# An adjacency kernel in split fp32: fewer VectorE steps in the second sweep, its steps placed for engines further ahead, and first loads in halves

## What was changed

- The variance plus epsilon is no longer made by a VectorE step of its own (`variance` is gone): ScalarE takes the square root straight from the variance with epsilon as bias, and the correction step adds epsilon itself.
- The copy of `dcur` into `dinv` is gone, `dinv` is written directly.
- Row blocks 0 and 7 (`WHOLE`) need no stored part in sweep 2: ScalarE copies their sums out of PSUM, in place of VectorE's copy or add. The bank that holds block 7's sum stays in use for that (`ah2_bank`), and rows 2 and 4 use an MLP bank.
- The add of `bm` for block 7 moves into turn 7.
- `LAGS`, `TAIL_LAGS`, `LAST_ACT` and `LAST_DVE` are set for ScalarE and VectorE about ten units ahead of TensorE; the positions of TensorE's steps (`LAST_PE`) stay.
- The first two units of `adj` are loaded and split in halves; the first blocks of x are loaded whole, both from ScalarE's queue. The row sums of turn 0 come a little later (`TURN0_LAG`).

```diff
-AH2 = {0: 0, 1: 1, 2: 2, 3: 0, 7: 1, 5: 1, 6: 0, 4: 2}
+AH2 = {0: 0, 1: 1, 2: 2, 3: 0, 7: 3, 5: 1, 6: 0, 4: 2}
...
 LAGS = [
-    (3, 2, 8, 9, 10, 11, 12, 14, 15, 15, 16, 18, 19, 21),
-    (4, 3, 9, 10, 11, 12, 13, 15, 15, 16, 18, 18, 19, 21),
-    (4, 3, 8, 8, 9, 10, 11, 13, 14, 15, 18, 19, 19, 23),
-    (4, 4, 8, 9, 10, 11, 14, 16, 17, 18, 19, 22, 22, 24),
-    (4, 4, 9, 11, 12, 13, 14, 15, 15, 16, 17, 18, 19, 21),
-    (4, 4, 8, 12, 13, 13, 16, 18, 19, 21, 21, 21, 22, 24),
-    (4, 4, 9, 11, 13, 15, 15, 16, 17, 17, 20, 20, 23, 23),
-    (1, 1, 6, 8, 12, 13, 11, 12, 13, 16, 18, 18, 21, 22),
+    (11, 3, 14, 14, 16, 16, 18, 18, 19, 20, 21, 22, 24),
+    (11, 3, 14, 15, 16, 17, 19, 18, 19, 20, 21, 22, 24),
+    (11, 3, 14, 15, 16, 17, 18, 18, 18, 20, 21, 22, 24),
+    (11, 4, 14, 16, 16, 17, 18, 18, 18, 19, 20, 21, 23),
+    (10, 3, 13, 14, 15, 16, 17, 17, 18, 19, 20, 21, 22),
+    (8, 3, 11, 12, 13, 14, 15, 15, 16, 17, 18, 19, 20),
+    (7, 2, 10, 11, 12, 13, 14, 14, 15, 16, 17, 18, 19),
+    (2, 2, 7, 9, 13, 14, 13, 14, 17, 19, 19, 22, 23),
 ]
...
 TAIL_NAMES = ("aggregate", "relu", "add", "stats", "sqrt", "root", "norm")
 TAIL_LAGS = [
-    (6, 9, 13, 14, 13, 15, 16),
-    (13, 13, 15, 20, 21, 22, 22),
+    (8, 10, 16, 20, 23, 22, 23),
+    (11, 11, 21, 22, 25, 24, 26),
 ]
...
-LAST_ACT = {"sums": 5, "relu0": 9, "degree_sqrt": 9, "relu1": 10, "relu2": 10, "sqrt": 14}
-LAST_DVE = {"bm": 8, "degree_value": 9, "degree": 10, "add": 11, "stats": 12, "moments": 13, "invert": 14, "newton": 15,
-            "norm": 16, "high": 17, "low": 18}
+LAST_ACT = {"sums": 8, "relu0": 11, "degree_sqrt": 12, "relu1": 13, "relu2": 15, "sqrt": 20}
+LAST_DVE = {"degree_value": 10, "degree": 13, "add": 17, "stats": 17, "moments": 18, "invert": 20, "newton": 20,
+            "norm": 21, "high": 21, "low": 22}
...
+FIRST = 2
...
+                if n < FIRST:
+                    for h in range(2):
+                        c = slice(h * BLOCK, (h + 1) * BLOCK)
+                        sp.dma_start(slot(n)[:, c], adj[source][:, c]).then_inc(s_a0[n][h], 16)
+                else:
+                    sp.dma_start(slot(n), adj[source]).then_inc(s_raw[n % RAW_SLOTS], 16)
...
-            act.dma_start(piece(res, 0, 0), x1[0][:, :HALF]).then_inc(s_x0[0][0], 16)
-            act.dma_start(piece(part, 0, 0), x2[0][:, :HALF]).then_inc(s_x0[1][0], 16)
+            act.dma_start(cols(res, 0), x1[0]).then_inc(s_x0[0], 16)
+            act.dma_start(cols(part, 0), x2[0]).then_inc(s_x0[1], 16)
...
+            def deviation(q, moments, count):
+                act.wait_ge(moments, count)
+                nc.scalar.activation(root[q][:, JT:2 * JT], meanvar[q][:, 1:2 * JT:2], ACT.Sqrt,
+                                     bias=eps_all[:, :]).then_inc(s_sqrt[q], 1)
+
+            def copy_aggregate(p, i):
+                act.wait_ge(s_used, NA + LAST[p] + 1)
+                if p >= 2:
+                    act.wait_ge(s_z, p - 1)
+                nc.scalar.activation(hid[p % 2][:, :], ah2_bank[AH2[i]][:, :], ACT.Copy).then_inc(s_copied, 1)
...
-            def variance(s, base, q=0):
-                dve.wait_ge(s, base + 3)
-                nc.vector.tensor_scalar(value[q], meanvar[q][:, 1:2 * JT:2], LN_EPS, None, ALU.add)\
-                  .then_inc(s_root[q], 1)
...
-                if i == 0:
-                    nc.vector.tensor_copy(hid[p % 2][:, :], ah2_bank[AH2[i]][:, :]).then_inc(s_agg, 1)
-                else:
-                    dve.wait_ge(s_part, i)
-                    nc.vector.tensor_tensor(hid[p % 2][:, :], ah2_bank[AH2[i]][:, :], cols(part, i),
-                                            ALU.add).then_inc(s_agg, 1)
+                dve.wait_ge(s_part, i)
+                nc.vector.tensor_tensor(hid[p % 2][:, :], ah2_bank[AH2[i]][:, :], cols(part, i), ALU.add)\
+                  .then_inc(s_agg, 1)
```

More of the change, by code:

```diff
@@ L52 @@
 assert all(j is None or LAST_OF[j] < FIRST_OF[i] for i, j in BEFORE2.items())
-STEP_NAMES = ("aggregate", "out", "relu", "add", "stats", "moments", "value", "sqrt", "recip", "square", "fix", "rstd",
-              "shift", "norm")
+STEP_NAMES = ("aggregate", "out", "relu", "add", "stats", "moments", "sqrt", "recip", "square", "fix", "rstd", "shift",
+              "norm")
 LAGS = [
[8 rows of a table removed]
[8 rows of a table added]
 ]
@@ L81 @@
 assert all(STEP_AT[p]["norm"] <= STEP_AT[p + 1]["norm"] for p in range(NB - 2))
+assert all(STEP_AT[p]["recip"] <= STEP_AT[p + 2]["moments"] for p in range(NB - 3))
+WHOLE = (0, NB - 1)
+ADDED = [i for i in ROWS2 if i not in WHOLE]
+COPIED = [i for i in ROWS2 if i in WHOLE]
 N7 = (NB - 1) * UPB
@@ L109 @@
 AT2 = {k: n for n, (kind, k) in enumerate(STREAM) if kind == "sweep2"}
-ROWACC_LAG = {k: min(4, 1 + k // 4) if k < UPB else max(0, 4 - (k - UPB) // 2) for k in range(N1)}
+TURN0_LAG = (1, 1, 2, 2, 2, 2, 2, 2, 3, 3, 3, 3, 4, 4, 4, 4)
+ROWACC_LAG = {k: TURN0_LAG[k] if k < UPB else max(0, 4 - (k - UPB) // 2) for k in range(N1)}
 ROWACC_AFTER = {}
@@ L150 @@
 LN2_STEPS = 4
-TAIL_STEPS = 9
-ROOT_STEPS = 4
+TAIL_STEPS = 8
 HALF = BLOCK // 2
@@ L192, in build @@
         root = [sb(f"root{q}", [P, 3 * JT]) for q in range(2)]
-        dcur = sb("dcur", [P, JT])
+        eps_all = sb("eps_all", [P, 1])
         tail_stats = wts[:, 0:JT * 6]
         tail_meanvar = wts[:, JT * 6:JT * 8]
-        tail_root = wts[:, JT * 8:JT * 12]
-        tail_value, tail_sroot, tail_fix, tail_rstd = [[tail_root[:, o + 2 * half:o + 2 * half + 2] for half in range(2)]
-                                                       for o in range(0, 4 * JT, JT)]
+        tail_root = wts[:, JT * 8:JT * 11]
+        tail_sroot, tail_fix, tail_rstd = [[tail_root[:, o + 2 * half:o + 2 * half + 2] for half in range(2)]
+                                           for o in range(0, 3 * JT, JT)]
+        tail_var = [tail_meanvar[:, half * JT + 1:(half + 1) * JT:2] for half in range(2)]
         rowsum = [part[:, 0:BLOCK] if g == 0 else rowacc[:, 0:BLOCK] for g in range(NB)]
@@ L215, in build @@
         mix_bank = bank("mix")
-        ah2_bank = [sum_bank[0][0], ah_bank, sum_bank[1][0]]
+        ah2_bank = [sum_bank[0][0], sum_bank[1][0], mlp_bank[0], ah_bank]
         z_bank = [sum_bank[0][1], sum_bank[1][1]]
-        s_x0 = [[sem(f"x{br}_first_loaded{h}") for h in range(2)] for br in range(2)]
-        s_a0 = [sem(f"raw_first_loaded{h}") for h in range(2)]
+        s_x0 = [sem(f"x{br}_first_loaded") for br in range(2)]
+        s_a0 = [[sem(f"raw{n}_first_loaded{h}") for h in range(2)] for n in range(FIRST)]
         s_x = [sem(f"x_loaded{k}") for k in range(NB)]
@@ L245, in build @@
         s_agg = sem("agg_ready")
+        s_copied = sem("agg_copied")
         s_z = sem("z_done")
@@ L263, in end_root, with root_count, aggregated @@
             return (2 * NB, 0)[p % 2] + p // 2, p % 2
+        def root_count(call, q=0):
+            if q == 1:
+                return 3 * call
+            turns = min(call, 2 * NB)
+            return turns // 2 * 7 + turns % 2 * 4 + 3 * (call - turns)
+        def aggregated(i):
+            return (s_copied, COPIED.index(i) + 1) if i in WHOLE else (s_agg, ADDED.index(i) + 1)
         def slot(n):
@@ L282, in loads @@
         def loads(n):
-            return 16 * (n // RAW_SLOTS + (n % RAW_SLOTS > 0))
+            return 16 * (n // RAW_SLOTS + (n % RAW_SLOTS >= FIRST))
         def split_count(n):
-            return n + 2
+            return n + 1 + FIRST
         def acc_count(k):
@@ L314, in load_x @@
                 sp.dma_start(cols(part, k), x2[k]).then_inc(s_x[k], 16)
[L316 to L320, removed]
             for n, (kind, k) in enumerate(STREAM):
-                if n == 0:
-                    continue
                 if kind == "turn":
@@ L352, in _ @@
             pool.memset(hid[0][:, :], 0.0).then_inc(s_ones, 1)
+            pool.memset(eps_all[:, :], LN_EPS).then_inc(s_ones, 1)
             pool.wait_ge(s_deg, 1)
@@ L437, in tail_sqrt @@
             def tail_sqrt(half):
-                act.wait_ge(s_tail[half], 4)
-                nc.scalar.activation(tail_sroot[half], tail_value[half], ACT.Sqrt).then_inc(s_tail_sqrt[half], 1)
+                act.wait_ge(s_tail[half], 3)
+                nc.scalar.activation(tail_sroot[half], tail_var[half], ACT.Sqrt, bias=eps_all[:, :]).then_inc(s_tail_sqrt[half], 1)
             x_high_first(0, 0)
-            high_first(0)
+            high_first(0, 0)
             x_high_first(1, 0)
-            high_first(1)
+            high_first(0, 1)
             x_high_first(0, 1)
             x_high_first(1, 1)
+            high_first(1, 0)
+            high_first(1, 1)
             for g in range(NB):
@@ L449, in _ @@
                     k = g * UPB + v
-                    if k > 0:
+                    if k >= FIRST:
                         high1(k)
@@ L460, in _ @@
                             act.wait_ge(s_gain, 1)
+                            act.wait_ge(s_ones, 2)
                         continue
@@ L474, in _ @@
```

(107 more changed lines are left out.)

27 lines of the change are left out of this document (12 added, 15 removed).

## What the kernel has to compute

```python
def conv(x, a, eps, W, b):
    ax = a @ x
    h = ax + (1.0 + eps[0]) * ax
    for i in range(3):
        h = relu(h @ W[i].T + b[i])
    return h
out1, out2 = conv(x, adj, eps1, W1, b1), conv(x2, adj, eps2, W2, b2)
x = layernorm(x + concatenate((out1, out2), axis=1) @ Wm.T + bm)

d = sum(adj, axis=1) ** (-0.5)
x = layernorm(x + relu((d[:, None] * adj * d[None, :]) @ x @ W))
```

## Where the time went without the edit

| what | before |
|---|---|
| time, median of 3 | 603.83 us (603.67 to 604.01) |
| profiled execution's own time | 603.75 us |
| its span | 602.0 us |
| TensorE matmul, busy | 589.5 us (98%) |
| VectorE, busy | 507.5 us (84%) |
| ScalarE, busy | 297.4 us (49%) |
| DMA | 112.29 MB, mean 187 GB/s |
| chain of waits, by engine | PE 81%, DVE 11%, issue 3%, DMA 2% |

### Its profile

One profiled execution on the slowest core, in us unless ns is written; L12 is line 12 of the kernel. 1 busy time (PEld: TensorE's weight loads), 2 busy tenths in 40 slices (PEclk: granted clock), 3 DMA queues, 4 the chain that ended last, 5 costly groups with the idle time before them and its releaser, 6 DMA issues.

```text
span 602.0 us, 7453 instructions
## 1 busy us (share of the span) xinstructions
PE 589.5 (98%) x2710; PEld 486.0 (81%) x2710; DVE 507.5 (84%) x825; ACT 297.4 (49%) x402; POOL 10.9 (2%) x21
## 2 busy tenths in 40 slices
PE   8999999999999999999999999999999999999994
PEld 4787788888888888888888888888888877888893
DVE  5999999989898969896968696787587965999997
ACT  6644543643363255324532363225454255778885
POOL 0000040000000000000000000000000000000001
PEclk9999999999999999999999999999999999999997
DMA  8966863544455435532542353334474555899962
GB/s 302 342 237 220 268 213 105 193 157 141 140 175 172 134 106 182 160 120 88 192 141 87 124 175 114 129 109 136 142 244 163 188 183 201 287 398 348 331 227 88
DMA packets 32996, 112.29 MB, mean 187 GB/s; under 512 B 3968, under 2 KB 4864, under 8 KB 32960
## 3 DMA queue, kind: packets, MB, share of 16 engines
q1 hardware_dynamic: 32112, 109.73, 53.7%
q0 software_dynamic: 560, 1.84, 0.8%
q10 hardware_dynamic: 288, 0.26, 0.2%
HBM read 109.71 MB, written 2.10 MB: 186 GB/s over the span
## 4 chain that ended last, share of the span: by engine, by line
PE 81%; DVE 11%; issue 3%; DMA 2%; SPq 1%; ACT 1%; DVEq 0%
PE sum L905 20%; PE sum L906 20%; PE sum L907 20%; PE ah L905 4%; PE ah L907 4%; PE ah L906 4%; DVE x_lo L551 4%; PE mix L945 2%; DVE a_lo L551 2%; PE mlp L936 2%; PE mlp L927 1%; PE mlp L926 1%; PE mlp L929 1%; DMA part<-x 1%; DMA raw<-adj 1%
## 5 line engine op out<-in xcount | busy, mean ns | idle before, releaser
L391 ACT ACTIVATE a_hi<-raw 128x1024 fp32r<-128x1024 f32 x155 | 163.3, 1061 | 204.9 <-PE ah L907 135.1
L551 DVE TENSOR_TENSOR a_lo<-raw,a_hi 128x1024 fp32r<-128x1024 f32 x155 | 188.8, 1222 | 58.8 <-ACT a_hi L391 58.1
L905 PE MATMUL sum<-a_hi,x_hi 128*128 128x512 f32 x512 | 202.1, 395 | 2.1 <-DVE a_lo L551 2.0
L907 PE MATMUL sum<-a_hi,x_lo 128*128 128x512 f32 x512 | 199.3, 389 | 0.0
L906 PE MATMUL sum<-a_lo,x_hi 128*128 128x512 f32 x512 | 199.3, 389 | 0.0
L568 DVE TENSOR_TENSOR rowacc<-rowacc,raw 128x1024 f32<-128x1024 f32 x120 | 146.4, 1220 | 0.1
L905 PEld LDWEIGHTS sum<-a_hi,x_hi 128*128 128x128 f32 x512 | 96.2, 188 | 24.6 <-issue 4.4
L907 PEld LDWEIGHTS sum<-a_hi,x_lo 128*128 128x128 f32 x512 | 96.1, 188 | 20.2
L906 PEld LDWEIGHTS sum<-a_lo,x_hi 128*128 128x128 f32 x512 | 96.2, 188 | 19.9 <-issue 0.7
L551 DVE TENSOR_TENSOR x_lo<-raw,x_hi 128x1024 fp32r<-128x1024 f32 x44 | 52.4, 1216 | 5.2 <-ACT x_hi L391 5.2
L391 ACT ACTIVATE x_hi<-raw 128x1024 fp32r<-128x1024 f32 x44 | 44.8, 1056 | 12.1 <-PE ah L907 6.7
(11 more groups left out here) (121 smaller groups left out, 562.5 us busy)
## 6 DMA issues: line engine op xcount, KB each, us to landing
raw<-adj SPq DMA_DIRECT2D x199, 512.0 KB, 3.4
res<-x SPq DMA_DIRECT2D x7, 256.0 KB, 5.6
part<-x SPq DMA_DIRECT2D x7, 256.0 KB, 7.3
out<-res POOLq DMA_DIRECT2D x7, 256.0 KB, 2.3
wts<-weights SPq DMA_DIRECT2D x1, 576.0 KB, 5.0
raw<-adj SPq DMA_DIRECT2D x2, 256.0 KB, 3.5
out<-res SPq DMA_DIRECT2D x2, 128.0 KB, 1.7
res<-x ACTq DMA_DIRECT2D x1, 128.0 KB, 3.4
```

The source lines that it names most:

```text
L391: nc.scalar.activation(hi[:, c], slot(n), ACT.Copy).then_inc(s_hi, 1)
L551: nc.vector.tensor_tensor(lo[:, c], slot(n), hi[:, c].bitcast(F32), ALU.subtract).then_inc(s_lo, 1)
L905: nc.tensor.matmul(acc[:, :], w_hi[:, wc], hi[:, ac], start=first, stop=False)
L907: return nc.tensor.matmul(acc[:, :], w_lo[:, wc], hi[:, ac], start=False, stop=last)
```

## Timing with the edit

Run time stayed within half a per cent, down by 0.37%.

The kernel takes 601.75 us (median of 8 runs, 600.74 to 602.65) where it took 603.92 us (8 runs) beside them: a ratio of 0.9963, with a 95% interval of 0.9954 to 0.9973. That is 2.2 us, or 0.37%, less. The span of the profiled execution fell by the same amount, from 602.0 to 599.8 us. In the chain of waits TensorE's share rose from 81% to 88%, and VectorE's fell from 11% to 6%.

What follows compares the result with a forecast made beforehand. TensorE's nearly gapless matmuls were taken to set nearly all the time, so only the two ends could move: 603.8 - 2.4 (end) - 0.4 (start) + 0.3 (stalls) = 601.3 us, range 599.7 to 602.9 us.

Steps and rivals of the forecast that it cites:

- The end: End of sweep 2: VectorE's backlog behind TensorE's last product should be gone, minus 2.4 us.
- the right half's sum: Row 4's right half, at the end: its sum taken out of PSUM sooner, 2.6 us less.
- two variance steps: Tail of sweep 2: two variance steps taken from VectorE, 0.4 us less.
- both halves share VectorE: Last 5 us: both halves of row 4 now share VectorE, 0.6 us back.
- its two reasons: Sweep 2: about 3.5 us of steps taken from VectorE; later places let it use 7 idle us between 480 and 500.
- The start: Ahead of unit 1: half loads return about half of TensorE's 1.46 us idle, later x pieces cost 0.3: minus 0.4 us.
- the later x pieces: Start of the kernel: x pieces that come later cost 0.3 us.
- The stalls: TensorE's out steps need VectorE seven or eight units ahead; its lead of about ten shrinks: 0.3 us added for short stalls.
- The strongest way to the other side: Sweep 2: full transfers prevent the lead, TensorE stalls at out steps, four units of 1.2 us, about 606 us; slower: 0.08.

## Looking back

### Why the prediction was right, and where one term was wrong

The prediction was 601.3 us in a range of 599.7 to 602.9, as 603.8 - 2.4 (the end) - 0.4 (the start) + 0.3 (stalls). Measured were 601.75 us.

**The main cause.** VectorE no longer has work left over when TensorE makes its last product. Row block 4 ends last, in two halves. Before, the sum of its right half was taken out of PSUM at 594.12 us, about 2.6 us behind the end of TensorE's last product (591.52 us), because VectorE was still at the adds and layernorm steps of row blocks 5 and 6. After, it is taken out at 591.68 us, and VectorE waits 2.19 us for it. The lead that the new places of the steps allow does this: when TensorE had done seven units of the second sweep, VectorE had split 12 before and 18 after. With the old places and the steps still removed, the kernel took 603.35 us and TensorE's wait at the end was back (1.51 us). With the new places and nearly all removed steps put back, it took 602.55 us and there was no backlog. So the places bring 1.3 us (603.87 - 602.55) to 1.6 us (603.35 - 601.75), and the removed steps 0.5 us (603.87 - 603.35) to 0.8 us (602.55 - 601.75). The 603.87 is the kernel before, without the new first loads, so what these bring is in the 1.3 and in the 0.5. Each of the ratios behind these times is known to about 0.1%, or 0.6 us. Among the places, the order of the last steps alone is worth 0.54 us (602.29 us with the old order).

**Both groups of places are needed.** With the new places for block 7's layers but the row ends as before it took 603.31 us: the lead was won and lost again in one wait of 8.83 us. With the new row ends but block 7's layers as before it took 609.22 us: TensorE waited 5.44 us. In both traces the engines kept to the order of their programs: ScalarE did no split for 11.12 us while a copy ahead of them waited for TensorE, and did three in a row behind it. So a step that waits for TensorE n units back caps the lead at n, and a step of ScalarE or VectorE that TensorE waits for demands a lead. The Trainium skill says in "Trainium Architecture — The Big Picture", section "Inside one NeuronCore", that each engine has its own instruction stream and meets the others only at semaphores; by that rule the two runs come out so, and the traces agree with it (8.83 and 5.44 us).

**The end, -2.4 us.** Right, as a mechanism and nearly in size. The prediction was that VectorE's backlog is gone when TensorE ends. The terms were 2.6 us for the right half's sum, 0.4 for two variance steps, and 0.6 back because both halves share VectorE; measured were 2.44 us and a net 0.21 us back, together 2.23. The variance steps measured 0.3 us: with them put back the last steps took 6.24 us for 5.92. What the prediction did not do is weigh its two reasons. It named about 3.5 us of removed work first (its own terms add up to 3.3 us, and VectorE's busy time from 480 us on fell by 2.46 us), and 7 idle us around 480 to 500 second. The runs put the second first.

**The start, -0.4 us.** This is the term that failed. The prediction was that loading the first units in halves gives back half of TensorE's idle time ahead of unit 1, the second 512 KB of adj, and that the total falls by it. The idle time ahead of unit 1 went from 1.46 to 0 us, more than the half that was predicted, and the later x pieces cost 0.3 us (first product at 6.22 for 5.92), as predicted. But that TensorE keeps what it wins at unit 1 was wrong: the 1.28 us shrank to 0.05 us by 57 us, in short waits, and the last product came no earlier (591.36 us for 591.24). With the first loads of before the kernel took 601.99 us, not to be told from 601.75. A gap on one engine was priced without asking what the engine meets next. VectorE is busy 58.45 of the 60 us from 25 us on, and the arrival of an x block stands in the chain of waits until 17.9 us, where it was 13.1 us before. Which of the two takes the gain back was not isolated.

**The stalls, +0.3 us.** Right in sign, and smaller: the last product starts 0.12 us later, though the first merge starts 0.06 us earlier (84.67 for 84.73), so 0.2 us at most are lost between. The two small terms missed in opposite ways, too much gained at the start and too much lost in stalls, and that they nearly cancel is luck.

**The strongest way to the other side** was that the lead doesn't form and TensorE stalls at several row ends until four units of 1.2 us are made up, 606 us. It did not happen in the changed kernel. With block 7's old places it did, and cost more: 609.22 us. TensorE stalled once, by 5.44 us, near the 4.8 predicted, and the lower clock behind the stall came on top.

### What to carry to other kernels

When an engine is full late in a kernel and idle earlier, ask which of its steps waits for another engine, and how many units behind: the smallest such distance is its lead, and the idle time in front of it is lost for good. Move all such steps together; placing one group for a long lead and leaving the other brought no more than the removed steps (603.31 us, beside 603.35 us with all places old) or cost 5 us (609.22 us). A gain at the start of a stream counts only if the start times still differ some tens of microseconds later.

### What the runs showed of the hardware

- Behind an idle time of 5.44 us TensorE's granted clock was 0.50, the lower of its two levels (1.2 GHz), for about 4 us. Products of 512 columns started every 0.43 us in place of 0.23, which by estimate cost another 2.2 us. The same was seen once at the start: behind an idle time of 2.80 us, in an execution of 603.4 us with the old first loads, products started every 0.43 us for about 3 us (granted clock 0.77 between 10 and 15 us). Behind the 1.46 us of the kernel before, the clock stayed at 1.00. The Trainium skill, in "TensorE: Matmul & The Clock Gate", section "Wait — 56ns, not 53.3ns?", gives 426.7 ns at 512 columns on the lower clock, and the trace agrees with it (0.43); on the full clock the Trainium skill has 215.7 ns there, and here the measurement is 0.227 us, in the split fp32 products.
- A square root on ScalarE over four columns took 207 ns from a finished value and 297 ns with epsilon as a bias operand in memory. The Trainium skill, in "ScalarE: Activation LUTs", section "What ACT_TABLE_LOAD costs", has about 93 ns for each such operand; the trace agrees (90 ns).
- TensorE's busy row hides waits of up to 0.16 us, since a matmul is recorded with 0.39 us and the next starts 0.23 us after it. The loss of most of the 1.28 us after the start can be seen only by setting the starts of equal products side by side.
